# Attention's small matmuls in pieces of 32 between the large ones, and the first half's solves in slot 0

**Profile.** How to read it: one execution, slowest core, us unless ns; L and a number is a source line. 1 busy time by engine, 2 the same in 40 slices (tenths; PEclk the granted TensorE clock), 3 DMA queues, 4 the chain that set the end, 5 groups by cost and what they waited for, 6 DMA issues and landing times. The chain is left out here.

```text
span 955.8 us, 27964 instructions
## 1 busy us (share of the span) xinstructions
PE 849.9 (89%) x11798; PEld 748.0 (78%) x11798; DVE 564.3 (59%) x1717; ACT 381.4 (40%) x782; POOL 483.4 (51%) x597
## 2 busy tenths in 40 slices
PE   8679999999849769998899799988886799999996
PEld 7459999999837657777678566877675699999996
DVE  6845556555355955567565725484567366666662
ACT  4334444444214313373426432561352444444441
POOL 2757889644633002870048012841311777756667
PEclk7669999999959979999999999997988999999998
DMA  9944454432150200011003200132102544445544
GB/s 310 216 112 122 122 140 123 123 122 87 49 142 24 45 3 21 9 42 27 4 4 68 78 15 15 25 67 60 49 13 68 170 141 143 129 136 119 121 85 37
DMA packets 78331, 80.90 MB, mean 85 GB/s; under 512 B 9798, under 2 KB 65265, under 8 KB 77694
## 3 DMA queue, kind: packets, MB, share of 16 engines
q1 hardware_dynamic: 63614, 57.37, 21.7%
q0 software_dynamic: 14592, 21.74, 10.3%
HBM read 46.70 MB, written 28.70 MB: 79 GB/s over the span
## 5 line engine op out<-in xcount | busy, mean ns | idle before, releaser
L954 DVE TENSOR_TENSOR e_hid<-e_sg,e_pu 128x320 f32<-128x320 f32 x256 | 124.7, 487 | 164.1 <-ACT e_sg L895 155.1
L895 ACT ACTIVATE e_sg<-e_pg 128x320 f32<-128x320 f32 x256 | 111.8, 437 | 209.9 <-PE e_pg L854 209.8
L279 POOL DMA_INDIRECT queue<-xn,slot x64 | 64.2, 1003 | 127.7 <-PE a_pc L1457 85.0
L852 PE MATMUL e_pg<-e_xlo,e_whi 128*128 128x320 f32 x256 | 96.7, 378 | 0.5 <-DVE e_xlo L917 0.5
L840 PE MATMUL e_po<-e_expert,e_hid 128*128 128x128 f32 x640 | 83.8, 275 | 1.3 <-DVE e_hid L954 1.3
L840 PE MATMUL e_po<-expert,e_hid 128*128 128x128 f32 x640 | 84.3, 275 | 0.0
L840 PEld LDWEIGHTS e_po<-e_expert,e_hid 128*128 128x128 f32 x640 | 79.9, 191 | 1.8 <-DVE e_hid L954 1.8
L840 PEld LDWEIGHTS e_po<-expert,e_hid 128*128 128x128 f32 x640 | 80.3, 191 | 0.1
L854 PE MATMUL e_pu<-e_xhi,e_whi 128*128 128x320 f32 x256 | 80.0, 312 | 0.0
L853 PE MATMUL e_pg<-e_xhi,e_wlo 128*128 128x320 f32 x256 | 79.9, 312 | 0.0
L853 PE MATMUL e_pu<-e_xhi,e_wlo 128*128 128x320 f32 x256 | 79.9, 312 | 0.0
(11 more groups left out here) (372 smaller groups left out, 2103.1 us busy)
## 6 DMA issues: line engine op xcount, KB each, us to landing
expert<-wexp_in SPq DMA_DIRECT2D x14, 512.0 KB, 5.2
e_expert<-wexp_in SPq DMA_DIRECT2D x14, 512.0 KB
e_xs<-queue SPq DMA_DIRECT2D x12, 327.5 KB, 3.8
expert<-wexp_in SPq DMA_DIRECT2D x14, 256.0 KB, 2.8
e_expert<-wexp_in SPq DMA_DIRECT2D x14, 256.0 KB, 2.7
queue<-r_zero SPq DMA_DIRECT2D x2, 1310.0 KB, 9.6
rows<-e_rows SPq DMA_DIRECT2D x8, 320.0 KB, 2.8
table<-xn SPq DMA_DIRECT2D x4, 524.0 KB
```

The source lines that it names most:

```text
L279: pool.indirect_dma_start(io.queue, bass.IndirectOffsetOnAxis(ap=k.slot[:, j, 1:2], axis=0), k.xn[:, j, :], None, bounds_check=SLOTS - 1, ...
L852: pe.matmul(out, whi[par][:, i, fs], xlo[par][:, cols], start=True, stop=False)
L895: act.activation(sg[n % 2][:], pg[n % 2][:, 0:HALF], ACT.Silu).then_inc(silued, 1)
L954: dve.tensor_tensor(hid[q % 2][:, f, c * HALF:c * HALF + HALF], sg[n % 2][:], pu[n % 2][:, 0:HALF], ALU.mult).then_inc(hidden, 1)
```

**Starting point.**

| | before |
|---|---|
| time, median of 3 | 958.69 us (957.65 to 959.62) |
| profiled execution, time / span | 957.66 / 955.8 us |
| PE busy over the span | 849.9 us (89%) |
| PE busy, 347 to 380 us (first group's stage) | 32.66 of 33 us, granted clock 0.97 |
| PE busy, 380 to 415 us | 34.25 of 35 us, granted clock 1.00 |
| PE busy, 520 to 560 us (a stage's end and the next one's begin) | 32.63 of 40 us, granted clock 0.91 |
| PE busy, 640 to 670 us (the last group's stage begins) | 25.05 of 30 us, granted clock 0.83 |
| the 1,024 value-solve matmuls, from / to | 341.5 / 655.8 us |
| DMA queue of kind "instruction" | 93 packets, 1.52 MB |

**Computes.**

```
attn = -einsum('bhncd,bhned->bhnce', kbc, kc) * strict_lower      # gram products
for i in range(1, chunk):                                          # inverse by substitution
    upd = einsum('...j,...ji->...i', attn[..., i, :], attn[..., :, :i])
    attn = attn.at[..., i, :i].add(upd)
attn = attn + eye(chunk)
u = attn @ vc                                                      # solve for the values
w = attn @ kbc                                                     # solve for the keys
def step(S, x):                                                    # one chunk after another
    a_loc = einsum('bhcd,bhed->bhce', qi, ki) * incl_lower
    ui = ui - wi @ S
    oi = qi @ S + a_loc @ ui
    S = S + einsum('bhcd,bhcv->bhdv', ki, ui)
```

**Change tried.** The blocks of gram products and solves are cut by chunk, into pieces of 32 matmul instructions, and a slot that holds such pieces splits its large matmuls in three instead of two, with a piece between. Second halves of the solves go to slots 1 and 2 (values) and 3 and 4 (keys). The first halves move from the end of the stage before into slot 0, with its large matmuls in seven parts between the pieces; in the first group's stage 12 large matmuls stand ahead of them. On VectorE the weighting of the inverse for the keys is split off and placed between the two `low_rows`, and `keep_w(g, 0)` comes after the statistics; on ScalarE `keep_u(g, 1)` comes after `silu_keys(a, 1)` and before `tanh_betas(a, 0)`.

```diff
-            def solve_values(g, half):
-                if half:
+            def solve_values(g, n):
+                if n == HCH:
                     pe.wait_ge(ukept, 2 * g + 1)
-                else:
+                elif n == 0:
                     pe.wait_ge(prepared, g + 1)
...
-                for i in range(HCH):
-                    n = half * HCH + i
-                    for s in range(SEQS):
-                        at = (i * SEQS + s) * DH
-                        for h in range(H):
-                            mm = pe.matmul(...)
-                mm.then_inc(usolved, 1)
+                for s in range(SEQS):
+                    at = (n % HCH * SEQS + s) * DH
+                    for h in range(H):
+                        mm = pe.matmul(...)
+                if n % HCH == HCH - 1:
+                    mm.then_inc(usolved, 1)
...
+                def first_slot():
+                    if not here:
+                        return large(0, 0, 1)
+                    for n in range(HCH):
+                        if not g and not n:
+                            at["keys"] = keys(a, 0, KEYS_BEFORE)
+                        solve_values(g, n)
+                        if n:
+                            large(0, n - 1, 7)
+                    for n in range(HCH):
+                        large(0, 3 + n, 7)
+                        solve_keys(g, n)
+
                 def slot(f):
-                    large(f, 0)
+                    if f == 0:
+                        return first_slot()
+                    split = 3 if (here and f < 5) or (ahead and 6 <= f < 10) else 2
+                    large(f, 0, split)
...
-                    if here and f == 1:
-                        solve_values(g, 1)
-                    if here and f == 3:
-                        solve_keys(g, 1)
...
-                    if ahead and f in (6, 7, 8, 9):
-                        gram(a, f - 6)
+                    if split == 3:
+                        for i in range(2):
+                            if here and f in (1, 2):
+                                solve_values(g, HCH + 2 * (f - 1) + i)
+                            if here and f in (3, 4):
+                                solve_keys(g, HCH + 2 * (f - 3) + i)
+                            if ahead and f in (6, 7, 8, 9):
+                                gram(a, f - 6, i)
+                            if not i:
+                                large(f, 1, 3)
...
-                    large(f, 1)
+                    large(f, split - 1, split)
...
-                if ahead:
-                    solve_values(a, 0)
                 if here:
                     output(2 * g + 1)
-                if ahead:
-                    solve_keys(a, 0)
...
+            KEYS_BEFORE = 12
+            KEYS_FIRST = (12, 3, 3, 10, 14)
...
-                if here:
-                    keep_u(g, 1)
                 if past:
                     route_keep(r, 1)
                 if ahead:
                     silu_keys(a, 1)
+                if here:
+                    keep_u(g, 1)
+                if ahead:
                     tanh_betas(a, 0)
```

More of the change, by code:

```diff
@@ L1377, in turn_values, with gram @@
                 mm.then_inc(vturned, 1)
-            def gram(a, j):
-                if j == 0:
+            def gram(a, j, i):
+                if i == 0 and j == 0:
                     pe.wait_ge(silued, UNITS * a + 4)
                     behind(pe, ukept, 2 * a)
-                else:
+                elif i == 0:
                     pe.wait_ge(masked, QUARTERS * a + j)
-                for i in range(QN):
-                    n = j * QN + i
-                    for s in range(SEQS):
-                        at = (i * SEQS + s) * 64
-                        for h in range(H):
[L1390 to L1393, removed]
-            def solve_values(g, half):
-                if half:
+                n = j * QN + i
+                for s in range(SEQS):
+                    at = (i * SEQS + s) * 64
+                    for h in range(H):
+                        mm = pe.matmul(pp[strip(h), 2, at:at + 64].rearrange("p (t c) -> p t c", t=2),
+                                       kq[strip(h), 1, n, s, :], kq[strip(h), a % 2:a % 2 + 2, n, s, :],
+                                       start=True, stop=True)
+                if i == QN - 1:
+                    mm.then_inc(grammed, 1)
+            def solve_values(g, n):
+                if n == HCH:
                     pe.wait_ge(ukept, 2 * g + 1)
-                else:
+                elif n == 0:
                     pe.wait_ge(prepared, g + 1)
@@ L1402, in solve_values, with solve_keys @@
                     behind(pe, oscaled, 2 * g)
-                for i in range(HCH):
-                    n = half * HCH + i
-                    for s in range(SEQS):
-                        at = (i * SEQS + s) * DH
-                        for h in range(H):
-                            mm = pe.matmul(pp[strip(h), 2, at:at + DH], solve_u[strip(h), n * SEQS + s, :],
-                                           vh[strip(h), n, s, :], start=True, stop=True)
-                mm.then_inc(usolved, 1)
-            def solve_keys(g, half):
-                if half:
+                for s in range(SEQS):
+                    at = (n % HCH * SEQS + s) * DH
+                    for h in range(H):
+                        mm = pe.matmul(pp[strip(h), 2, at:at + DH], solve_u[strip(h), n * SEQS + s, :],
+                                       vh[strip(h), n, s, :], start=True, stop=True)
+                if n % HCH == HCH - 1:
+                    mm.then_inc(usolved, 1)
+            def solve_keys(g, n):
+                if n == HCH:
                     pe.wait_ge(wkept, 2 * g + 1)
-                else:
+                elif n == 0:
                     pe.wait_ge(weighted, g + 1)
                     behind(pe, crossed, 2 * g)
[L1418 to L1425, removed]
+                for s in range(SEQS):
+                    at = (n % HCH * SEQS + s) * CHUNK
+                    for h in range(H):
+                        mm = pe.matmul(po[strip(h), 1, at:at + CHUNK], kn[g % 2][strip(h), n, s, :],
+                                       solve_w[strip(h), n * SEQS + s, :], start=True, stop=True)
+                if n % HCH == HCH - 1:
+                    mm.then_inc(wsolved, 1)
             def read(g, n):
@@ L1606, in stage, with large @@
                 at = {"keys": 0, "values": 0, "scales": 0}
-                def large(f, part):
-                    share = lambda counts: (counts[f] + 1 - part) // 2 if f < len(counts) else 0
+                def large(f, part, parts):
+                    share = lambda counts: counts[f] * (part + 1) // parts - counts[f] * part // parts if f < len(counts) else 0
                     if ahead:
-                        at["keys"] = keys(a, at["keys"], share(KEYS_AT))
+                        at["keys"] = keys(a, at["keys"], share(KEYS_AT if g else KEYS_FIRST))
                     if here:
@@ L1832, in prepare, with prepare_keys @@
                 dve.transpose(solve_u.rearrange("p g i -> p i g"), inv[:]).then_inc(prepared, 1)
+            def prepare_keys(a):
                 dve.wait_ge(prepared, a + 1)
@@ L2061, in stage @@
                     dve.wait_ge(added, 2 * r + 2)
-                if here:
-                    keep_w(g, 0)
                 for n in range(NCH):
@@ L2067, in stage @@
                     even(g, n)
+                    if here and not n:
+                        keep_w(g, 0)
                     if here and n < NCH - 1:
@@ L2105, in stage @@
                 if later:
-                    for b in range(2):
-                        low_rows(g + 2, b)
+                    low_rows(g + 2, 0)
+                if ahead:
+                    prepare_keys(a)
+                if later:
+                    low_rows(g + 2, 1)
                 if here:
```

**Outcome.** Run time stayed within half a per cent, up by 0.50%.

| | before | changed |
|---|---|---|
| first comparison, median of 30 each | 959.28 us | 964.51 us |
| ratio, 95% interval | | 1.0050 (1.0028 to 1.0071) |
| second comparison, beside the experiments, medians of 35 and 12 | 955.35 us | 959.32 us |
| ratio, 95% interval | | 1.0056 (1.0029 to 1.0083) |

On 958.69 us the first ratio is 4.8 us. The profiled execution of the first comparison took 972.89 us, well above that kernel's median, so the profile after is read mainly from the second one (958.56 us, span 956.8 us).

The account below looks back on a forecast made before the run. The prediction took TensorE to bound the kernel where the change acts. Its terms, -15 us (waits and clock) + 15 (passages) + 3 (ScalarE copy), made about 3 us slower: 961.5 us, range 951 to 969.

Parts of the forecast that it names:

- issue waits behind long blocks: In the three stages TensorE bounds, pieces of 32 end most of attention's about 16 us of waits: 12 us off.
- 15 us of passages: In the three bound stages, each separate block of small matmuls costs about 0.33 us beside its work: 15 us more.
- a later ScalarE copy: Second values solve ends in slot 2; ScalarE copies it before the queries' tanh: about 1 us a stage, 3 us more.
- a slow clock: The stretch that ran at a lower granted clock behind a long block of small matmuls recovers: 3 us off.
- 45 new blocks in the three stages that TensorE bounds: Slots 0, 1 to 4 and gram slots: 15 more separate small-matmul blocks a stage, 45 in all, 15 us.
- nothing in the first and last: First and last stage wait for other engines, so no passage cost was counted there.
- The way to the other side: Faster, about 951 us, if passages overlap or all 16 us of waits go and the clock holds; faster by over 0.2%: 0.33.

**Why the prediction was right.**

The prediction was 961.5 us, slightly slower, with a range of 951 to 969 us; the kernel went to 964.51 us in a comparison that had 959.28 us before, 4.8 us more by the ratio (1.0050), where about 3 us were forecast.

**The main cause: each separate block of small matmuls between large ones costs TensorE 0.26 to 0.33 us for the way in and back out, and the change adds 54 blocks; the issue waits that it ends are worth less.** In the changed kernel one piece of 32 takes 0.31 us beyond its own 0.27 us and the steps of the large matmuls around it; in the kernel before the same sum gave 0.33 us. Over a long stretch at full clock (the second group, up to the seventh update of its recurrence) 14 blocks more made TensorE busy 3.7 us longer, 0.26 us each. In all of attention it was busy 413.8 us instead of 400.2 us, with the same matmuls and the same mean clock. Counted in the order of the instructions, the blocks are 3 more in the stage ahead of the first group, 15, 14 and 14 in the next three and 8 in the last: 54, which is 14 to 17 us. The test that settles it is the one that cut the pieces in half again: 57 blocks more, the same work in the same slots, and the kernel took some 19 us longer than the changed one, 0.33 us a block; in a middle stage, at full clock, two times 8 more blocks cost 2.1 and 2.6 us. The Trainium skill, "TensorEngine Tiling (Array Packing)", Key Properties, says that changing the tiling mode drains TensorE; it gives no price. The trace is in line with that rule, at 0.26 to 0.33 us for the way in and back out; the drain itself no trace shows.

**What the pieces bring is real, and smaller.** The prediction took 12 us off for issue waits behind long blocks. They went from 16.4 to 5.7 us, 10.7 us less. With only the second halves of the solves put back into blocks of 128 they were 14.4 us again, and the time did not move (ratio 1.0048 against 1.0056): there, waits and passages cancel. The prediction only supposed that the instructions arrive late in these waits; the DMA records of the traces show it. Attention has 80 issue waits in the eight profiled executions, and 79 of them end 1.20 to 1.53 us after a packet of 16,384 bytes has landed in the queue of kind "instruction" that carries 93 such packets; of all matmuls about one in ten starts that long after one. A packet holds some 256 instructions, by an estimate from these records (1.52 MB for 23,884 matmuls, weight loads and others of TensorE), and in the kernel before no two of these packets start less than 3.25 us apart in attention. A block of 128 small matmuls with its 128 weight loads uses up one packet in about 1.1 us (four times 0.27 us). The Trainium skill, "Runtime: NRT & Kernel Launch", Instruction fetch mechanics, says that instructions come in blocks of 16 KiB and that crossing a boundary is mostly hidden; this trace agrees on the block (93 packets, 1.52 MB) and not on the cost (waits of up to 2.9 us, 16.4 us in all, before the change).

**The sum.** 14 to 17 us of passages less 10.7 us of waits are 3 to 6 us more, and 4.8 us were measured. That it comes so near is in part luck: the last group's slots 1 to 4 took 24.5 and 21.3 us in the two profiled executions of the changed kernel, at granted clocks of 0.50 and 0.75. Nor is the balance even over the stages: between the kernel before and the second profile of the changed one it is 1.7 us more in the stage ahead of the first group, 6.4 us more at the start of the first group, 0.6 us more in the second, 7.0 us less at the start of the third, and 1.7 us more at that of the last. The prediction forecast 3 us more: 15 us of passages and 3 us of a later ScalarE copy, less 12 us of issue waits and 3 us of a slow clock. The mechanism was right. Four terms were off or incomplete, and their errors partly cancel:

- It took 12 us off for issue waits, and 10.7 us went.
- It counted 45 new blocks in the three stages that TensorE bounds (43 were added there) and nothing in the first and last, where 11 were added. The stage ahead of the first group took 52.4 us instead of 50.8 for three blocks more, and with the gram products whole again 50.5 us: TensorE bounds that stretch too, which has no issue waits to win back.
- It took 3 us off for a slow clock behind a long block in the third group. That came: from the last transposes of the stage before to the third update of the recurrence, this group went from 39.1 us (clock 0.91) to 32.0 us (1.00). 5.6 us of this are issue waits; TensorE's busy time fell by 0.45 us although 10 blocks came in, so the clock gave some 3 us (an estimate, at 0.26 us a block). That the long block had lowered it is not shown: with the first halves put back as long blocks the clock was 1.00 there too. And the changed kernel has a new slow stretch: in the first group twelve key matmuls were put ahead of the solves, which left three large matmuls in each of slots 1 and 2, and from the first to the third update the clock was 0.83 in both its profiles, 1.00 before. The prediction did not see this.
- It priced a later ScalarE copy at 3 us of waiting before the queries. The wait is there, 1.1 us in all, and 1.9 us that TensorE had waited for ScalarE's activation of the keys are gone.

The start of the first group, timeline of TensorE in the changed kernel:

```profile
341.16 0.77 PE L1286 MATMUL a_pz<-a_xhi,tap_hi 128*128 128x512 f32 x1 [9.50 <-DVE a_xlo L1781]
341.73 0.63 PE L1286 MATMUL a_pz<-a_xlo,tap_hi 128*128 128x512 f32 x1
...
346.00 0.63 PE L1286 MATMUL a_pz<-a_xhi,tap_lo 128*128 128x512 f32 x1
346.55 0.99 PE L1406 MATMUL a_pp<-a_vh,a_low 32*32 32x32 f32 x64
```

The keys put ahead do not fill the wait for the inverse. They wait themselves, 9.5 us, for a VectorE operation (a_xlo, the low part of their input) that stands behind the inverse's transpose in VectorE's order, and then run 0.43 us apart where 0.24 us is the step at full clock: right behind that idle time the granted clock is at the lower of its two levels (1.2 GHz). From the last transposes to the third update the first group went from 36.6 to 43.0 us, the largest loss of any stretch.

**What each part is worth.** Undone alone, against the 0.50 to 0.56% of the whole: the gram pieces give back 0.44%, the move of the first halves about 0.4%, the second halves' pieces 0.08%; each with some 0.35% of uncertainty, so the shares are rough and add up to more than the whole. The loss that was cheapest to mend was in the first group, where putting the keys among the pieces and the solves first (with more large matmuls among the last group's pieces too) gave back 0.3%; of that group's 6.4 us about 2 us are this order, and all went when the first halves were put back, where the clock gave 1.5 us.

**The way to the other side** was that the passages overlap with what the pieces leave free, or that the issue waits go whole and the clock holds: 951 us. The passages did not overlap. The waits went to a third, the clock held in the middle stages, and that did not pay for the passages. By the prediction's own terms even 16 us of waits would have made only 1 us less (-16 - 3 + 15 + 3), 957.7 us; 951 us needed passages that cost half.

**What to carry to other kernels.**

Price every passage between full-array and 32x32 matmuls from the timeline, as the step from large to small, the longer last step, and the late second large one, and multiply by the number of blocks before cutting a block up. Cutting pays where the waits of the uncut block are longer than the new passages: here it cancelled for blocks of 128; for blocks of 64 (the gram products) it lost, as 15 passages stood against 2.4 us of waits. Look at the DMA queue of the instructions before calling a wait unexplained: here nearly every one ended 1.2 to 1.5 us after a packet had landed. Work moved ahead of a wait fills it only if its own inputs do not come from behind the same wait on another engine.

**What the runs showed of the hardware.**

TensorE waited for its own instructions: 79 of 80 otherwise unexplained waits ended 1.20 to 1.53 us after a packet of 16,384 bytes of its instruction queue had landed. A block of 32x32 matmuls between 128x128 matmuls of 512 columns cost 0.26 to 0.33 us beside its own work. The 32x32 matmuls follow each other every 8.4 ns on average (32 in 0.27 us).

In the first group's slots 1 to 4 the granted clock was 0.82 or 0.83 in all four executions that had pieces of 32 or longer blocks between few large matmuls (three in each of slots 1 and 2), though TensorE was busy 18.3 of 20.0 us there in the changed kernel and its longest idle time was 1.2 us. With pieces of 16 between the same large matmuls it was busy 17.1 of 19.5 us and the clock was 1.00. What decides this no run shows.
